# Clearing a small tile on Pool after each row transfer of the first ten batches

**Trace summary.** How to read it: one execution, slowest core, us unless ns; L and a number is a source line. 1 busy time by engine, 2 the same in 40 slices (tenths; PEclk the granted TensorE clock), 3 DMA queues, 4 the chain that set the end, 5 groups by cost and what they waited for, 6 DMA issues and landing times.

```text
span 593.0 us, 11622 instructions
## 1 busy us (share of the span) xinstructions
PE 450.4 (76%) x3088; PEld 346.3 (58%) x3089; DVE 341.8 (58%) x1022; ACT 207.0 (35%) x610; POOL 371.3 (63%) x324
## 2 busy tenths in 40 slices
PE   2997886978759562750039989989999999999954
PEld 2995665646547441420028768768778767777623
DVE  5874989787686734830015545546556545555347
ACT  3453565334243321100005444434434444434300
POOL 6470000276676767777716788888888888878800
PEclk9997999577586777985559999999999999999985
DMA  6329331073263346299455787888888878863065
GB/s 207 95 96 335 124 134 30 20 251 91 79 231 100 87 127 236 78 213 251 124 150 82 128 140 130 147 139 138 147 137 141 143 135 141 148 119 77 16 237 193
DMA packets 64792, 82.94 MB, mean 140 GB/s; under 512 B 14272, under 2 KB 53824, under 8 KB 64756
## 3 DMA queue, kind: packets, MB, share of 16 engines
q1 hardware_dynamic: 35252, 52.14, 30.3%
q0 software_dynamic: 27200, 27.98, 26.4%
q10 hardware_dynamic: 2304, 2.37, 1.8%
HBM read 42.67 MB, written 43.93 MB: 146 GB/s over the span
## 4 chain that ended last, share of the span: by engine, by line
POOL 33%; issue 27%; DMA 15%; DVE 12%; PE 10%; ACT 1%; POOLq 1%; SPq 0%; DVEq 0%; ACTq 0%
POOL slots L363 21%; DMA sums<-ysb,tin 12%; POOL sums L383 9%; PE ps L817 3%; DVE rden L621 2%; DMA fin<-sums 2%; PE ps L1053 2%; DVE prob L595 2%; POOL rstd L358 1%; DVE nm L586 1%; PE ps L1067 1%; DMA x_all<-x 1%; DVE xn L543 1%; DVE st L533 1%; POOL ctx_lo L333 1%
## 5 line engine op out<-in xcount | busy, mean ns | idle before, releaser
L383 POOL DMA_INDIRECT sums<-ysb,tin x132 | 205.0, 1553 | 58.4 <-issue 33.9
L363 POOL DMA_INDIRECT slots<-xr,dest x128 | 127.7, 997 | 54.8 <-issue 36.7
L1053 PE MATMUL ps<-w_all,hts 128*128 x528 | 138.5, 385 | 7.9 <-issue 5.2
L754 DVE COPY hts<-ps 128x256 f32<-128x256 f32 x132 | 56.0, 424 | 110.5 <-PE ps L1044 109.3
L1053 PEld LDWEIGHTS ps<-w_all,hts 128*128 128x128 f32 x528 | 100.3, 192 | 25.6 <-issue 12.2
L506 ACT ACTIVATE ysb<-ps 128x256 f32<-128x256 f32 x132 | 50.7, 384 | 111.2 <-DMA sums<-ysb,tin 104.2
L1044 PE MATMUL ps<-cst,tin 128*128 128x128 f32 x264 | 51.8, 279 | 43.8 <-DMA tin<-slots 42.4
L1067 PE MATMUL ps<-w_all,ats 128*128 x264 | 84.7, 403 | 0.0
L1044 PEld LDWEIGHTS ps<-cst,tin 128*128 128x128 f32 x264 | 36.4, 143 | 61.9 <-issue 50.0
L492 ACT ACTIVATE opened_t<-ps 128x128 f32<-128x128 f32 x132 | 36.2, 275 | 74.0 <-PE ps L1053 73.4
L763 DVE SCALAR_TENSOR_TENSOR act_t<-opened_t,tin,ps 128x128 f32<-128x128 f32 x132 | 45.9, 348 | 20.9 <-DVE opened_t L758 20.9
(11 more groups left out here) (155 smaller groups left out, 648.3 us busy)
## 6 DMA issues: line engine op xcount, KB each, us to landing
tin<-slots SPq DMA_DIRECT2D x132, 144.5 KB, 2.9
w_all<-w_exp SPq DMA_DIRECT2D x3, 2304.0 KB, 10.4
fin<-sums SPq DMA_DIRECT2D x12, 400.0 KB
sums<-pad SPq DMA_DIRECT2D x2, 1664.0 KB, 8.3
w_all<-w_exp SPq DMA_DIRECT2D x1, 2688.0 KB, 12.2
slots<-pad SPq DMA_DIRECT2D x17, 144.5 KB, 7.2
slots<-pad ACTq DMA_DIRECT2D x16, 144.5 KB, 9.2
sums<-ysb,tin POOLq DMA_INDIRECT x132
```

The costliest lines, as they stand in the source:

```text
L363: pool.indirect_dma_start(slots[:], bass.IndirectOffsetOnAxis(ap=dest[:, B % XR, r:r + 1], axis=0), xr[:, B % XR, :], None).then_inc(rows_ ...
L383: pool.indirect_dma_start(sums[j % NSUM][:], bass.IndirectOffsetOnAxis(ap=tin[:, j % RING, ID:ID + 1].bitcast(U32), axis=0), ysb[:, j % YR ...
L754: v.tensor_copy(hts[:, s % 2], ps[:, s % 2, 0:KC * P].rearrange("p (k t) -> p k t", k=KC)).then_inc(lt_ready, 1)
L1053: last = t.matmul(ps[:, 2 + s % 2, 0:2 * FI].rearrange("p (t n) -> p t n", t=2), hts[:, s % 2, k, :], w[:, k], start=(k == 0), stop=(k == ...
```

**Starting point.**

| What | us |
|---|---|
| median of three runs | 592.29 |
| the profiled execution | 595.04 |
| its span in the profile | 593.0 |
| Pool busy | 371.3 (63%) |
| Pool's 128 row transfers (L363), from the first start to the last start | 114.0 to 299.1 |
| Pool idle ahead of row transfers, "issue" | 36.7, 122 times |
| Pool idle ahead of row transfers, until VectorE's `dest` (L684) | 18.0, 6 times |
| first transfer of batch 10 starts | 238.12 |
| last row transfer on its way, then the first tile read that the chain shows | 2.83, from 299.07; read from 303.13 |
| chain that ended last: row transfers on Pool (L363) | 21% of the span |
| chain: "issue" | 27% of the span |

**Reference program.**

```python
x = x + xattn(layernorm(x), ctx, ctx, Wq, bq, Wk, bk, Wv, bv, Wo, bo)
h = layernorm(x).reshape(-1, 256)
scores = sigmoid(h @ gate_w.T)
...
tki = top_k(masked, 8)[1]
tkw = 2.5 * take(scores, tki) / sum
g = silu(einsum('th,eih->tei', h, w_gate))
u = einsum('th,eih->tei', h, w_up)
routed = einsum('tei,ehi->th', g * u * combine[:, :, None], w_down)
x = x + routed + shared(h)
```

**Patch.** A tile `pause` of 100 partitions by 176 fp32 elements is added, and a semaphore `paused`. After each of the eight transfers of batches 0 to 9, Pool clears that tile; from the second clear on, the clear waits for the one before. That is 80 more Pool instructions. Nothing reads the tile. Batches 10 to 15 stay as they were.

```diff
+        pause = tmp("pause", [S, 176])
...
-        run_ready = sem("run_ready")
+        run_ready = sem("run_ready"); paused = sem("paused")
...
                 for r in range(TOPK):
                     pool.indirect_dma_start(slots[:], bass.IndirectOffsetOnAxis(ap=dest[:, B % XR, r:r + 1], axis=0),
                                             xr[:, B % XR, :], None).then_inc(rows_out[B % XR], 16)
+                    if B < 10:
+
+                        if B or r:
+                            pool.wait_ge(paused, TOPK * B + r)
+                        pool.memset(pause[:], 0.0).then_inc(paused, 1)
```

**After the run.** Change in run time: +2.4%.

The kernel with the clears took 606.15 us (median of ten runs, 601.32 to 609.68) against 592.58 us before (ten runs, 587.91 to 593.28). The ratio is 1.0238 with a 95% interval of 1.0202 to 1.0275. That is 13.6 us by the medians and 14.1 us by the ratio. The profiled execution took 604.37 us, its span is 602.4 us.

The account below looks back on a forecast made before the run. Pool was taken to bound the loop of transfers, power, shift and `dest`. The change removes nothing and adds 80 x 0.23 = 18 us to the kernel before (592.58 us), giving 610 us, range 603 to 621 us.

Parts of the forecast that it names:

- Pool's wait for the destinations is no slack for work between transfers: Pool's 3.05 us wait for VectorE's `dest` follows VectorE's own 4.22 us wait for Pool's power, so Pool work lengthens the loop.
- All 80 clears count, and the later stages are only shifted: Row transfers of batches 0 to 9: all clears lie on the path, 80 x 0.23 = 18 us; tile stage only shifted.
- The forecast's other side: Transfers 1.5 us apart disturb weight loads less; loop or tile stage wins back the cost, about 592 us; within 1%: 0.05.
- The cost of one clear, 0.23 us: Between two row transfers on Pool, a clear of estimated 0.24 us busy time should cost about 0.23 us.
- the issue gap does not hide the work: Pool's 0.30 us issue gap ahead of a transfer was said to hide none of the work put there.
- the place where the number column and the power stand between two trains: Pool, 223.87 to 224.78 us: gap 0.91 instead of 0.30, transfer 0.05 us longer, read as 0.66 us for 0.67 of work.

**Why the prediction was right in its direction and mechanism, and too high in one term.**

**What set the measured time.** Between the first and the last row transfer Pool and VectorE hand work to each other in a ring: eight or sixteen transfers, Pool's power for the second norm, VectorE's shift and destinations, the next transfers. The 80 clears stood inside Pool's part of this ring, and each added 0.158 us on average, so that the stretch grew from 185.05 to 197.68 us (12.6 us). That is nearly all of the 13.6 us by which the median rose, from 592.58 to 606.15 us. With clears of 16, 176 and 352 columns the stretch grew by 1.4, 12.6 and 24.1 us, and the medians by 0.7, 13.6 and 23.9 us. TensorE's mean granted clock in the first ten batches' part of the stretch fell from 0.73 to 0.66, but it was 0.66 with 176 and with 352 columns alike, while that part took 136.7 and 148.3 us: the clock does not set this time.

**Pool's wait for the destinations is no slack for work between transfers: right.** Pool stood idle for 3.05 us in each pair of batches, and the prediction held that this wait only follows from Pool's own lateness. It stayed at 3.04 us while VectorE's wait for Pool grew from 4.22 to 5.47 us. Forty clears of 176 columns between the transfers cost 6.1 us; the same forty moved into that wait cost nothing that can be measured (592.9 against 592.57 us). The idle time is room only for work that VectorE does not wait for.

**All 80 clears count, and the later stages are only shifted: right.** The last 48 transfers went in one train, 61 us long before and after (238.12 to 299.07, and 250.13 to 311.09). The stages behind gave nothing back that grew with the clears: from the first add of the tile stage to the last it took 245.1 us with 16 and with 176 columns and 245.0 with 352. The one profile of the kernel before has 247.3 us there, and the kernel with forty clears in the wait 246.0. A difference between executions is the likely reason, but with one profile of each kernel it is not shown; the medians rose as the stretch did, to within 1 us, in all five kernels with clears. The forecast's other side, that transfers sent further apart would win the cost back, did not come in: twice the columns cost 1.8 times the time.

**The cost of one clear, 0.23 us, was too high: the step that failed.** The prediction put the busy time at 0.24 us and said that the issue gap does not hide the work. The busy time was 0.26 us, close. But a transfer that has a clear in front of it starts 0.19 us after the clear, where it starts 0.30 us after a bare transfer, so 0.11 us of each clear is hidden: 0.26 + 0.19 - 0.30 = 0.15 us. Times 80 that is 12 us (12.6 by the starts) instead of 18, so this term was over 5 us too high. The forecast of 610 us missed the measured 606.15 us by only 4 us because the median rose by 1.0 us more than the stretch, which no term of the sum foresaw; that part of the closeness is luck. The prediction had read the opposite from the place where the number column and the power stand between two trains. There the gap shrank too, from 0.30 to 0.21 us, but the transfer behind them took 1.04 us instead of 0.99, which ate more than half of the gain; behind a clear the transfer took 1.00 us. Why it is longer behind the power is not shown; a change of batch alone is not the reason, as in the kernel before the 48 transfers of the last six batches take 0.99 to 1.00 us, but for the first of them. A price was carried from one kind of instruction to another with a correction that belongs to the first kind.

The Trainium skill, Perfetto Trace Analysis, section "GPSIMD Engine Instruction", advises timing Pool's instructions "by the start-to-start spacing of consecutive instructions", not by the reported duration. The traces agree: a clear of 16 columns is reported with 0.13 us and moves the next transfer by 0.01 us (pitch 1.31 against 1.30 us), one of 176 columns is reported with 0.26 us and moves it by 0.15 us.

**What stays open.** The ratio puts the change at 14.1 us, with its interval from about 12.0 to 16.3 us, and the stretch of the row transfers accounts for 12.6. The remaining 1 to 1.5 us is not resolved: the first row transfer alone starts anywhere between 113.25 and 117.89 us in the six profiles, with nothing changed ahead of it but the name and size of a tile.

**What to carry to other kernels.**

An engine's idle time in a loop is free room only for work placed after the last thing that another engine waits for. Follow the wait back: where its releaser was itself just released by the waiting engine, anything put ahead of that hand-over costs all that it adds to the engine's pitch, and the same work put behind it is free up to the length of the wait (here 2.36 us of clears in a wait of 3.04 us). Price an extra instruction by the pitch from start to start with and without it, and, where no such pair exists, give a range from no hiding to all of the issue gap hidden (here the gap was 0.30 us, and 0.11 us of it was hidden).

**What the runs showed that was not expected.**

The gap of 0.30 us between two row transfers with nothing in between is not lost to a short instruction put there. With a clear of any width in between it was 0.19 us (16, 176 and 352 columns alike), the clear itself started within 0.02 us of the transfer's reported end, and the cost was then linear in the width: pitches of 1.31, 1.45 and 1.59 us, which is 0.8 to 0.9 ns for a column. Also, the clear at the end of a train overlaps the next short instruction in the records: it starts at 234.43 us and lasts 0.26, and the number column starts at 234.64.
